# Layer 3's norm applied by ScalarE, separate buffers, new instruction orders and 23 more clock-keeping products

## The diff under test

1. VectorE no longer applies layer 3's norm with four operations of 128 x 128. It computes `-mean * rstd` for the group in one operation of 128 x 4 (`shift_of_3`), and ScalarE computes `Relu(x * rstd + shift)` graph by graph, four operations where there was one of 128 x 512.
2. Layer 2's norm has its tile to itself, and its writer waits for layer 2's transposes of the group before instead of for layer 3's ReLU.
3. The lists of calls of GpSimd, ScalarE, VectorE and TensorE are in a new order, most of all for the first groups; in the middle each group has a few calls exchanged.
4. TensorE's list has 23 more clock-keeping products: 21 at the start, 2 at the end.

```diff
-        xn["L3"] = xn["L2"]
+        shift_3 = sb("shift_3", [P, GB])
...
             def rsqrt(s, g):
                 u = of(s, g)
                 pool.wait_ge(stats_done[s], g + 1)
+                if s == "L3":
+                    wait_from(pool, hN1_done, g)
...
             def open_nodes(g):
-                act.wait_ge(xn_done["L3"], graphs_of(g))
+                act.wait_ge(xn_done["L3"], g + 1)
                 wait_from(act, xT_in_psum["L3"], g)
                 wait_from(act, ag_in_psum[1], g)
-                nc.scalar.activation(hN[1][:, :], xn["L3"][:, :], ACT.Relu).then_inc(hN1_done, 1)
+                for b in range(GB):
+                    last = nc.scalar.activation(part(hN[1], b), graph(x_sb, g, b), ACT.Relu,
+                                                scale=rstd["L3"][:, b:b + 1],
+                                                bias=shift_3[:, b:b + 1])
+                last.then_inc(hN1_done, 1)
...
                 elif s == "L2":
-                    wait_from(dve, hN1_done, g)
+                    wait_from(dve, xT_in_psum["L2"], g)
...
+            def shift_of_3(g):
+
+                dve.wait_ge(rstd_done["L3"], 2 * (g + 1))
+                wait_from(dve, hN1_done, g)
+                nc.vector.scalar_tensor_tensor(shift_3[:, :], stats["L3"][:, :, 1], -1.0,
+                                               rstd["L3"][:, :], ALU.mult, ALU.mult)\
+                    .then_inc(xn_done["L3"], 1)
...
-            normalise("L3", 3)
+            shift_of_3(3)
+            normalise("L2", 4)
...
             scores_0(0)
-            keep_clock_up(4, ps["L1"])
             project("L0", 1, None)
-            keep_clock_up(6, ps["L1"])
+            keep_clock_up(12, ps["L1"])
             mix_0(0)
...
             transpose_weights()
+            count_above(*FLAG_SUMS[0])
             open_layer("L0", 2)
-            count_above(*FLAG_SUMS[0])
-            keep_clock_up(5, ps["L1"])
+            keep_clock_up(1, ps["L1"])
+            read_flag(0)
+            keep_clock_up(1, ps["L1"])
...
+            keep_clock_up(1, ps_hn, (s_prep_dve, PREP_TRANSPOSED - 1))
             han_projection(1)
             prob_transposed("L1", 0)
+            keep_clock_up(4, ps_hn)
             open_layer("L0", 3)
             mix("L1", 0, xn["L1"])
             mix_0(2)
             project("L0", 3, (values_copied["L0"], 2))
+            keep_clock_up(6, ps_hn)
+            open_layer("L1", 1)
             pieces_transposed("L0", 3)
-            open_layer("L1", 1)
+            keep_clock_up(4, ps_hn)
             scores_0(3)
...
             han_projection(2)
+            keep_clock_up(2, ps_hn)
...
             prob_transposed("L2", 0)
+            keep_clock_up(1, ps_hn)
             han_projection(3)
             mix_2(0)
             open_layer("L1", 2)
+            keep_clock_up(4, ps_hn)
+            scores_1(2)
...
+            candidate_products(2, 2, (values_copied["L0"], 7))
             neighbour_sum(1, 3, (ag_lo_done[2], 2))
-            candidate_products(2, 2, (values_copied["L0"], 7))
...
-            keep_clock_up(2, ps["L0"], (layer_done["L0"], 15))
             update_products(2, 15, (z_done[3], 14))
-            keep_clock_up(10, ps["L0"])
+            keep_clock_up(14, ps["L0"], (layer_done["L0"], 15))
```

More of the change, by code:

```diff
@@ L494, in score_pieces_2 @@
                       projected_sb["L2"][:, :, D:DA].rearrange("p b t -> p t b"))
+            rsqrt("L0", 0)
             attention_mask("L0", 0)
-            rsqrt("L0", 0)
             score_pieces_0(0)
             rsqrt("L0", 1)
-            attention_mask("L1", 0)
+            residual_and_bias(0)
             attention_mask("L0", 1)
             score_pieces_0(1)
-            residual_and_bias(0)
+            rsqrt("L0", 2)
+            residual_and_bias(1)
+            attention_mask("L1", 0)
+            rsqrt("L1", 0)
             attention_mask("L0", 2)
-            rsqrt("L0", 2)
-            rsqrt("L1", 0)
             score_pieces_0(2)
-            attention_mask("L0", 3)
-            residual_and_bias(1)
+            attention_mask("L2", 0)
             rsqrt("L0", 3)
@@ L512, in _ @@
             rsqrt("L1", 1)
+            attention_mask("L0", 3)
             score_pieces_0(3)
             rsqrt("L2", 0)
-            attention_mask("L2", 0)
+            attention_mask("L0", 4)
             residual_and_bias(2)
+            residual_and_bias(3)
             score_pieces_2(0)
-            residual_and_bias(3)
             rsqrt("L1", 2)
-            attention_mask("L2", 1)
             attention_mask("L1", 2)
+            residual_and_bias(4)
             rsqrt("L0", 4)
@@ L524, in _ @@
             rsqrt("L2", 1)
+            score_pieces_0(4)
+            rsqrt("L1", 3)
+            attention_mask("L2", 1)
+            open_lo(0)
             attention_mask("L1", 3)
[L526 to L529, removed]
             score_pieces_2(1)
-            attention_mask("L0", 5)
-            residual_and_bias(4)
             gru_diff(1, 0)
             rsqrt("L0", 5)
-            attention_mask("L2", 2)
+            attention_mask("L0", 5)
             rsqrt("L2", 2)
@@ L540, in _ @@
             score_pieces_0(5)
-            attention_mask("L1", 4)
+            attention_mask("L2", 2)
             open_lo(1)
@@ L544, in _ @@
             score_pieces_2(2)
+            attention_mask("L1", 4)
+            new_lo(2, 0)
+            residual_and_bias(5)
+            gru_diff(1, 1)
+            attention_mask("L0", 6)
+            attention_mask("L2", 3)
+            new_lo(1, 1)
             rsqrt("L0", 6)
-            residual_and_bias(5)
-            new_lo(2, 0)
-            gru_diff(1, 1)
+            rsqrt("L3", 2)
             rsqrt("L2", 3)
-            attention_mask("L0", 6)
-            new_lo(1, 1)
-            residual_and_bias(6)
             rsqrt("L1", 5)
-            rsqrt("L3", 2)
             score_pieces_0(6)
+            open_lo(2)
             gru_diff(3, 0)
-            open_lo(2)
             gru_diff(2, 1)
             score_pieces_2(3)
+            attention_mask("L0", 7)
             new_lo(2, 1)
-            attention_mask("L2", 3)
             attention_mask("L1", 5)
             gru_diff(1, 2)
-            attention_mask("L0", 7)
             rsqrt("L2", 4)
             rsqrt("L0", 7)
+            residual_and_bias(6)
             attention_mask("L1", 6)
@@ L740, in _ @@
             new_lo(1, 14)
+            rsqrt("L3", 15)
             gru_diff(3, 13)
-            rsqrt("L3", 15)
             open_lo(15)
@@ L933, in _ @@
             copy_values_0(0)
-            encode_time()
             copy_pieces("L0", 0)
+            relu_transposed("L0", 1)
             relu_part("L0", 0)
-            relu_transposed("L0", 1)
             exponentials("L0", 0)
             copy_values_0(1)
+            encode_time()
             copy_pieces("L0", 1)
@@ L961, in _ @@
             copy_values_0(3)
+            elu_exp(2)
             layer_1_input(1)
-            elu_exp(2)
             sum_above_one(2)
@@ L979, in _ @@
             exponentials("L2", 0)
-            relu_transposed("L0", 4)
             copy_prob("L2", 0)
             layer_1_input(2)
+            relu_transposed("L0", 4)
+            edges_in_place(0)
             relation_transposed(2)
@@ L988, in _ @@
             exponentials("L1", 2)
+            copy_pieces("L0", 4)
             open_state(0)
             open_state_hi(0)
+            copy_prob("L1", 2)
+            edges_in_place(1)
+            relu_transposed("L2", 1)
+            relu_part("L0", 4)
             sum_hi(1, 0)
-            copy_prob("L1", 2)
-            relu_transposed("L2", 1)
             copy_values(1)
-            edges_in_place(1)
-            copy_pieces("L0", 4)
             add_hidden_bias(1, 0)
-            relu_part("L0", 4)
             layer_1_input(3)
@@ L1031, in _ @@
             sum_hi(1, 1)
+            edges_in_place(2)
             copy_values(2)
@@ L1034, in _ @@
             reset_gate(1, 1)
+            copy_pieces("L2", 2)
             add_hidden_bias(1, 1)
-            copy_pieces("L2", 2)
+            new_hi(2, 0)
+            new_nodes(2, 0)
             relation_transposed(4)
-            update_gate(1, 1)
-            new_nodes(2, 0)
-            new_hi(2, 0)
             relu_part("L2", 2)
+            candidate(1, 1)
             elu_negative(5)
             sum_hi(3, 0)
-            candidate(1, 1)
             elu_exp(5)
+            update_gate(1, 1)
+            exponentials("L2", 2)
+            reset_gate(3, 0)
+            copy_prob("L2", 2)
+            new_hi(1, 1)
             relu_part("L1", 4)
-            exponentials("L2", 2)
-            new_hi(1, 1)
-            copy_prob("L2", 2)
             add_hidden_bias(3, 0)
-            reset_gate(3, 0)
+            exponentials("L1", 4)
             new_nodes(1, 1)
-            exponentials("L1", 4)
+            copy_prob("L1", 4)
             relu_transposed("L0", 6)
+            update_gate(3, 0)
```

(218 more changed lines are left out.)

74 lines of the change are left out of this document (32 added, 42 removed).

## The program it belongs to

```python
def _layernorm(x, axis=-1, eps=1e-05):
    m = jnp.mean(x, axis=axis, keepdims=True)
    v = jnp.var(x, axis=axis, keepdims=True)
    return (x - m) / jnp.sqrt(v + eps)

h = jnp.maximum(_layernorm(x), 0.0)
x = x + L0(h, adj)     # attention, softmax over axis 1, elu, output projection
h = jnp.maximum(_layernorm(x), 0.0)
x = x + L1(h, adj)     # relation attention, scores from cos(adj * time_w)
h = jnp.maximum(_layernorm(x), 0.0)
x = x + L2(h, adj)     # attention, softmax over axis 2
h = jnp.maximum(_layernorm(x), 0.0)
x = x + L3(h, adj)     # 3 times:
    # m = h @ weight[i];  aggr = A^T m;  r, z = sigmoid(gates)
    # n = tanh(i_n + r * h_n);  h = (1 - z) * n + z * h
```

## Where the time went without the edit

| | before |
|---|---|
| median of 3 runs | 494.13 us |
| the profiled execution's own time | 493.44 us |
| its span in the profile | 491.3 us |
| TensorE busy | 468.1 us (95%) |
| VectorE busy | 431.6 us (88%) |
| ScalarE busy | 428.2 us (87%) |
| GpSimd busy | 361.4 us (74%) |
| mean granted clock of TensorE | 0.992 |

### Profiler output for the unedited kernel

How to read it: one execution, slowest core, us unless ns; L and a number is a source line. 1 busy time by engine, 2 the same in 40 slices (tenths; PEclk the granted TensorE clock), 3 DMA queues, 4 the chain that set the end, 5 groups by cost and what they waited for, 6 DMA issues and landing times.

```text
span 491.3 us, 10113 instructions
## 1 busy us (share of the span) xinstructions
PE 468.1 (95%) x3038; PEld 398.8 (81%) x3038; DVE 431.6 (88%) x1335; ACT 428.2 (87%) x1021; POOL 361.4 (74%) x446
## 2 busy tenths in 40 slices
PE   6777888999999999999999999999999999999986
PEld 6656667888888989898888989898888888778775
DVE  8887899988999999999999999999989987978543
ACT  3688889998999999999999999999999898887642
POOL 6865698897977979787888879798875956663431
PEclk9997999999999999999999999999999999999999
DMA  7894000000000000000000000000000000000001
GB/s 169 205 290 112 1 2 2 1 1 1 24 2 2 21 2 23 0 25 0 23 1 3 23 0 24 1 23 1 24 1 24 2 23 0 24 0 23 18 4 44
DMA packets 20635, 14.37 MB, mean 29 GB/s; under 512 B 2656, under 2 KB 17760, under 8 KB 20576
## 3 DMA queue, kind: packets, MB, share of 16 engines
q1 hardware_dynamic: 19728, 13.41, 10.0%
q10 hardware_dynamic: 848, 0.23, 0.3%
HBM read 9.44 MB, written 4.19 MB: 28 GB/s over the span
## 4 chain that ended last, share of the span: by engine, by line
PE 73%; ACT 9%; DVE 6%; POOL 5%; issue 3%; DMA 2%; POOLq 0%; DVEq 0%; ACTq 0%
PE ps_side L2685 7%; PE ps_row L2544 5%; PE ps_row L2574 5%; PE ps_z L2691 4%; PE ps_side L2544 4%; PE ps_side L2691 4%; PE ps_z L2693 4%; PE ps_side L2693 4%; PE ps_side L2692 4%; PE ps_z L2692 4%; PE ps_L L2653 3%; PE ps_row L2660 3%; PE ps_L L2610 2%; PE ps_row L2670 2%; ACT prob_L L797 2%
## 5 line engine op out<-in xcount | busy, mean ns | idle before, releaser
L431 POOL TENSOR_TENSOR diff<-hTf,gate_r 128x512 f32<-128x512 f32 x48 | 63.7, 1335 | 24.1 <-ACT gate_r L898 24.0
L415 POOL TENSOR_TENSOR rstd_L<-veps_L,minus_half 128x4 f32<-128x4 f32 x62 | 69.6, 1123 | 5.2
L797 ACT ACTIVATE prob_L<-prob_L,negm_L 128x128 f32<-128x128 f32 x184 | 71.4, 398 | 0.0
L436 POOL TENSOR_TENSOR hT_lo<-hTf,hT_hi 128x512 fp32r<-128x512 f32 x32 | 41.6, 1301 | 34.5 <-ACT hT_hi L904 34.4
L1638 DVE SCALAR_TENSOR_TENSOR xn_L<-x_sb,stats_L,rstd_L 128x128 f32<-128x128 f32 x192 | 58.2, 368 | 6.1 <-ACT hN L856 3.7
L2685 PE MATMUL ps_side<-adj_sb,hN 128*128 128x128 f32 x384 | 51.5, 277 | 0.3 <-ACT hN L910 0.3
L2685 PEld LDWEIGHTS ps_side<-adj_sb,hN 128*128 128x128 f32 x384 | 47.9, 191 | 3.5 <-ACT hN L910 1.2
L460 POOL TENSOR_SCALAR mask_L<-adj_sb 128x512 bf16<-128x512 int32 x30 | 45.7, 1525 | 3.0 <-ACT adj_sb L919 1.5
L1626 DVE BATCH_NORM_STATS2 stats_L<-x_sb 128x6 f32<-128x256 f32 x124 | 45.8, 418 | 0.6 <-POOL rstd_L L415 0.4
L1740 DVE SCALAR_TENSOR_TENSOR gate_r<-gate_r,hidden_n 128x512 f32<-128x512 f32 x48 | 33.8, 705 | 8.2 <-ACT gate_r L887 5.9
L1754 DVE SCALAR_TENSOR_TENSOR gate_z<-gate_z,diff 128x512 f32<-128x512 f32 x48 | 34.1, 711 | 7.4 <-POOL diff L431 6.9
(11 more groups left out here) (238 smaller groups left out, 1543.1 us busy)
## 6 DMA issues: line engine op xcount, KB each, us to landing
out_dram<-x_sb SPq DMA_DIRECT2D x16, 256.0 KB, 2.3
x_sb<-in_x_dram SPq DMA_DIRECT2D x1, 768.0 KB, 8.4
adj_sb<-in_adj_dram SPq DMA_DIRECT2D x1, 768.0 KB, 7.1
x_sb<-in_x_dram SPq DMA_DIRECT2D x2, 256.0 KB, 4.8
adj_sb<-in_adj_dram SPq DMA_DIRECT2D x2, 256.0 KB, 5.2
w_ih_sb<-in_L_gnn_w_ih_dram SPq DMA_DIRECT2D x1, 192.0 KB, 4.8
w_hh_sb<-in_L_gnn_w_hh_dram SPq DMA_DIRECT2D x1, 192.0 KB, 5.0
w_l_sb<-in_L_gnn_weight_dram SPq DMA_DIRECT2D x1, 192.0 KB, 3.3
```

The source lines that it names most:

```text
L415: nc.gpsimd.tensor_tensor(rstd[u][:, :], veps[u][:, :], minus_half[:, :], ALU.pow).then_inc(rstd_done[s], 1)
L431: nc.gpsimd.tensor_tensor(diff[k][:, :], hTf[k][:, :], gate_r[k][:, :], ALU.subtract).then_inc(diff_done[k], 1)
L436: nc.gpsimd.tensor_tensor(hT_lo[k + 1][:, :], hTf[k + 1][:, :], hT_hi[k + 1][:, :].bitcast(F32), ALU.subtract).then_inc(new_hT_lo[k], 1)
L797: nc.scalar.activation(part(prob[u], b), part(prob[u], b), ACT.Exp, bias=negm[u][:, b:b + 1], scale=-1.0, accum_out=psum_row[u][:, b:b + 1])\
```

## Measured

The kernel now needs 0.85% more time.

The changed kernel takes 498.63 us (498.44 to 498.80, 4 runs) against 494.40 us of the kernel before: ratio 1.0085, interval 1.0056 to 1.0114. It is 4.2 us slower.

The account below looks back on a forecast made before the run. The prediction took TensorE to bound the middle, with gains only at the start: 494.1 - 2.5 (clock) - 1.5 (orders, lighter VectorE) + 0.5 (products outside idle time) + 0.5 (ScalarE) = 491.1 us, range 487.0 to 495.5.

Parts of the forecast that it names:

- TensorE bounds the middle, work taken from VectorE gives nothing back.: Middle, 125 to 250 us: TensorE busy for all 125.00 us, VectorE and ScalarE each about 5.7 us idle; no gain there.
- ScalarE gains at most 0.97 us a group; tight, but it fits: 0.5 us.: Middle: ScalarE's added norm work, at most 4.5 us in 125 us, fits into 5.7 us idle; charged +0.5 us.
- The strongest way to the other side: Middle: ScalarE, 99% full, delays TensorE 0.3 us in each of 14 groups (+4 us), early gain 2 us: 496 us; slower 0.16.
- The new products keep the clock up: -2.5 us.: Start: ten new products at TensorE's 2.24 us wait for GpSimd's score pieces keep its clock at the upper level, -2.5 us.
- The new orders and the lighter VectorE take 1.5 us out of the start.: Start: new orders and norm operations VectorE no longer does take about 1.5 us out of 12 us early idle time.
- The end I leave as it is.: End of the kernel: taken as unchanged, with no term in the sum.

## Looking back

### Why the prediction was wrong

The forecast was 491.1 us, faster; the kernel took 498.63 us, 4.2 us slower than before. Two causes are shown by runs that take them out, both on ScalarE. The main one is layer 3's norm on ScalarE: with it put back on VectorE alone the kernel took 496.21 us, 2.4 us less, and moved into the kernel before, in the old orders and with layer 2's own tile, it cost over 7 us (501.75 us). The other is the new place of the sine behind the first exponentials, which costs two more table loads of 1.28 us: with that call alone put back it took 496.27 us, 2.4 us less. With both put back it took 493.83 us (ratio to the kernel before 0.9989, interval 0.9974 to 1.0004).

A third, smaller loss lies under these two. The kernel with both put back ran at a mean clock of 0.998 to 1.000, and the two executions of the kernel before at 0.997 beside it took 492.88 and 493.01 us, some 0.9 us less. Its profile is 2.3 us ahead of the kernel before at the first ReLU of layer 3, 1.0 us at the sixth, 0.7 us at the twelfth and 0.4 us behind at the end. What is left of the change there is the new orders, the products and layer 2's own tile, and no run separates the orders from the tile.

- **"TensorE bounds the middle, work taken from VectorE gives nothing back."** Not borne out as a strict limit. VectorE lost 5.3 us of work in 125 us and the period rose, but ScalarE's work rose at the same time. When in the changed kernel layer 1's ReLU was moved from ScalarE to VectorE, the period of a group was 26.94 us, under the 27.05 us of the kernel before, although ScalarE was busy for 26.06 us a group, more than the 25.87 us before; VectorE was busy for 25.3 us and not 25.7 us. So TensorE's 125.00 busy us of 125 were no floor: it did the same products in 26.8 busy us a group. Whether the lighter VectorE gave this isn't shown.
- **"ScalarE gains at most 0.97 us a group; tight, but it fits: 0.5 us."** This is the main step that failed: the term charged at 0.5 us measured 2.4 us. The size of the work was nearly right: four norm operations hold ScalarE's list for 1.54 us where one held it for 0.54, though one takes 502 ns and not at most 401. That it fits into ScalarE's idle time was wrong. From 125 to 375 us a group of 27.05 us left ScalarE idle for 1.18 us (10.9 us in all); 7.0 us of the 10.9 were waits for TensorE's transposes, sums and gates at given places of a fixed list, and 1.7 us were waits for VectorE's norm, which the change removes. After the change 7.3 us of idle time stayed, 0.80 us a group, 6.1 us of it waits for TensorE. Busy time rose from 25.87 to 26.62 us a group, and only half of that rise found idle time: the period grew by 0.37 us, to 27.42 us. The strongest way to the other side had named this mechanism and nearly its size, 0.3 us a group; the mistake was to take it for the unlikelier case. With layer 1's ReLU of 0.63 us a group off ScalarE, and the norm left there, the period fell to 26.94 us.
- **"The new products keep the clock up: -2.5 us."** The mechanism was right: the granted clock is 1.00 from 44 to 48 us where it was 0.50, and with the number of products of before the kernel took 499.74 us, 1.1 us more by the medians. That is under half of the forecast, with what the products cost already in it. Its slowest execution, whose clock fell three times, was 3.3 us late at the first ReLU of layer 3, so what they are worth differs from one execution to the next.
- **"The new orders and the lighter VectorE take 1.5 us out of the start."** This step failed, by what it did not look at: where the first sine stands among ScalarE's exponentials. The start was only 0.4 us shorter at the first ReLU of layer 3, and 2.7 us shorter with the sine back at its place (61.31 us against 64.00 us). So there was an early gain, and the table loads took most of it. How much of the 2.7 us is the orders' and how much the better clock's isn't separated. What the lighter VectorE does while the pipeline fills depends on the orders: from the first to the sixth group the norm on ScalarE took 132.3 us and the norm on VectorE 133.7 us in the new orders, but 135.1 us and 132.3 us in the old ones.
- **"The end I leave as it is."** Wrong. After the twelfth group the changed kernel lost 3.9 us. With the norm back on VectorE 2.7 us of that went; the other 1.2 us stayed, in orders made for the other norm. It is not the two products added at the end: without the new products this stretch is as long (136.5 us against 136.6 us). No run takes the orders of the end apart, so that part is open.
- **The orders as a whole.** The norm moved alone, in the old orders, took 501.75 us, ratio 1.0131; in the new orders and with the products the whole change is at 1.0085. The new orders and products suit the new norm, but do not pay for it.

### What to carry to other kernels

Before work is moved to an engine that is 95% busy, take its idle time apart: what is a wait on another engine at a fixed place of its list may not be there to fill, and here only 0.38 of 1.18 us a group was filled. Exchange work between engines by what each pays in its own form: four operations of 368 ns taken off VectorE shortened nothing here, and cost 1.0 us of list on ScalarE, which had no room. After any reordering of ScalarE's list, count the table loads in the trace first; two loads at the start cost as much here as the move of the norm did in the same orders. And compare a gain of the orders at equal clock: a better clock can hide what they cost.

### What the runs showed of the hardware that was not expected

A table load shows as 1283 ns, and its removal is worth about that: two fewer gave 2.3 us at the first ReLU of layer 3 and 2.4 us in the time. The Trainium skill, "ScalarE: Activation LUTs", section "What ACT_TABLE_LOAD costs", has the same 1283 ns and adds a drain of about 1380 ns to each switch. Here the load for the sine starts 0.02 us after the end of the operation ahead of it, and the sine 1.29 us after the start of the load; the measurement decides: no such drain is seen.

The spread of the kernel before goes with TensorE's clock. In 19 runs of it on one chip, those with a mean granted clock of 0.997 took 492.24 to 493.13 us, those with 0.988 took 495.25 to 496.20 us. Kernels with the added products are more even. The changed kernel, with its clock at 0.997 to 1.000, stayed within 498.44 to 498.80 us in 4 runs; with the norm back, the sine back, or both, 10 runs each spanned 1.7, 1.1 and 1.2 us, where the 19 runs spanned 4.0 us. Without the new products, 4 runs of the changed kernel spanned 2.9 us. A lower clock still occurs with them: 0.993 in the slowest run with the norm back.
